# An attention graph layer on one core: table and projection stages joined, and another order of SyncE's requests in the fused stage

## The edit

Outside the fused stage the tables and the projections share one set of tiles and no longer have a stage border between the loads of the one and the work of the other. The first batch of x and the weights are loaded, and the first batch normalised, while the tables are made. Each edge list has its own semaphore, so that the tables begin with the destinations alone. The penalties (pens) are computed at the start of the projections' VectorE work, and the stores of pens and of the 18 small pieces of lines go out among the projections' stores. In the fused stage the request for the second pair of destinations moves from ahead of the chunk's rows to behind the request for ef_raw.

```diff
@@ build
-        edge_tables(nc, t, src, dst, edge_type, edge_weight, dstrow_d, pens_d, line_d, src_d, rel_d, norm_d, past_d)
+        p = projection_tiles(nc)
+        edge_tables(nc, t, p, x, wq, wk, wv, src, dst, edge_type, edge_weight, dstrow_d, src_d, rel_d, norm_d, past_d)
...
@@ edge_tables, SyncE
+            load_edges(0, dst, dst_i, dst_in)
+            load_batch(sp, p, x, 0)
+            load_edges(1, src, src_i, src_in)
+            load_edges(2, edge_type, typ_i, typ_in)
+            load_edges(3, flat_w, nrm_f, nrm_in)
+            for i, m in enumerate((wq, wk, wv)):
+                sp.dma_start(p["w"][:, :, i * D:(i + 1) * D], m.rearrange("(c p) n -> p c n", p=P)).then_inc(p["w_in"], 16)
...
+            load_batch(sp, p, x, 1)
...
-            sp.wait_ge(pens_ready, ST)
-            sp.dma_start(pens_d[0:full * P, :].rearrange("(c p) e -> p c e", p=P), pens[:, 0:full, :]).then_inc(stored, 16)
-            sp.dma_start(pens_d[full * P:TSTEPS, :], pens[0:TSTEPS - full * P, full, :]).then_inc(stored, 16)
-            sp.wait_ge(lines_ready, 1)
-            for h in range(H):
...
@@ edge_tables, VectorE
+            dve.wait_ge(p["std_ready"], 1)
+            nc.vector.reciprocal(p["rstd"][:, :, :], p["std"][:, :, :]).then_inc(p["rstd_ready"], 1)
+            dve.wait_ge(p["rstd_ready"], 1)
+            for j in range(B):
+                nc.vector.tensor_scalar(p["xn"][:, j, :], p["xin"][:, j, :], p["mv"][:, j, 0:1], p["rstd"][:, j, :],
+                                        ALU.subtract, ALU.mult).then_inc(p["xn_ready"], 1)
...
-            done(nc.vector.memset(pens[:, :, :], -BIG))
-            for st in range(ST):
...
@@ node_projections, SyncE
             stores(0)
-            load(2)
+            load_batch(sp, p, x, 2)
+            full = TSTEPS // P
+            sp.wait_ge(pens_ready, ST)
+            sp.dma_start(pens_d[0:full * P, :].rearrange("(c p) e -> p c e", p=P), pens[:, 0:full, :]).then_inc(p["stored"], 16)
+            sp.dma_start(pens_d[full * P:TSTEPS, :], pens[0:TSTEPS - full * P, full, :]).then_inc(p["stored"], 16)
+            store_lines(0, H // 2)
...
@@ attend, SyncE
                     if is_step(U * m + U):
                         load_dsts(m + 1, 0)
-                        load_dsts(m + 1, 1)
                     if v % 2 == 0 and is_chunk(2 * i + v // 2 + 1):
                         load_idx(2 * i + v // 2 + 1, (v // 2 + 1) % 2)
                     if v % 2 == 1 and is_chunk(2 * i + v // 2):
...
                         load_chunk(2 * i + v // 2, quads)
                     if is_quad(m + 3):
                         load_ef(m + 3)
+                    if is_step(U * m + U):
+                        load_dsts(m + 1, 1)
                     if is_quad(m + 1):
                         store_mlp(m + 1)
```

More of the change, by code:

```diff
@@ L96, in build @@
         t["one"] = sb("t_one", [P, 1])
-        edge_tables(nc, t, src, dst, edge_type, edge_weight, dstrow_d, pens_d, line_d, src_d, rel_d, norm_d, past_d)
+        p = projection_tiles(nc)
+        edge_tables(nc, t, p, x, wq, wk, wv, src, dst, edge_type, edge_weight, dstrow_d, src_d, rel_d, norm_d, past_d)
         with ExitStack() as att_ctx:
             att = att_ctx.enter_context(nc.sbuf_tensor("att", [P, BLOCKS, H, HD1], F32, side="right"))
-            with nc.sbuf_tensor("q", [P, BLOCKS, D], F32) as q:
-                node_projections(nc, t, q, att, x, wq, wk, wv, kv_d)
+            with nc.sbuf_tensor("q", [P, BLOCKS, D], F32, side="right") as q:
+                node_projections(nc, t, p, q, att, x, kv_d, pens_d, line_d)
                 attend(nc, t, q, att, edge_attr, w1, b1, w2, b2, kv_d, mlp_d, dstrow_d, pens_d, line_d, src_d)
@@ L133, in phase, with projection_tiles, load_batch, edge_tables @@
     return ctx, sb, ps, sem
-def edge_tables(nc, t, src, dst, edge_type, edge_weight, dstrow_d, pens_d, line_d, src_d, rel_d, norm_d, past_d):
-    ctx, sb, ps, sem = phase(nc)
+B = 7
+BATCHES = BLOCKS // B
+X_LOADS = 2
+ST = -(-TSTEPS // P)
+assert BATCHES * B == BLOCKS
+def projection_tiles(nc):
+    ctx, sb, ps, sem = phase(nc)
+    p = {"phase": (ctx, sb, ps, sem)}
+    p["w"] = sb("w_qkv", [P, 2, 3 * D])
+    p["xin"] = sb("xin", [P, B, D])
+    p["stats"] = sb("stats", [P, B, 6])
+    p["mv"] = sb("mv", [P, B, 2])
+    p["std"] = sb("std", [P, B, 1])
+    p["rstd"] = sb("rstd", [P, B, 1])
+    p["xn"] = sb("xn", [P, B, D])
+    p["dstrow"] = sb("dstrow", [P, ST, 2, P], BF16)
+    p["drow"] = sb("drow", [P, ST, GE])
+    p["pens"] = sb("pens_all", [P, ST, PENS], BF16)
+    p["lines"] = sb("lines", [1, CH, LINE])
+    p["w_in"] = sem("w_in")
+    p["x_in"] = sem("x_in")
+    p["stats_ready"] = sem("stats_ready")
+    p["mv_ready"] = sem("mv_ready")
+    p["std_ready"] = sem("std_ready")
+    p["rstd_ready"] = sem("rstd_ready")
+    p["xn_ready"] = sem("xn_ready")
+    p["stored"] = sem("late_stored")
+    p["pens_set"] = sem("pens_set")
+    return p
+def load_batch(sp, p, x, i):
+    wait(sp, p["xn_ready"], B * i)
+    last = isinstance(i, int) and i == BATCHES - 1
+    full = B - 1 if last else B
+    rows = x[bass.ds(i * (B * P), full * P), :].rearrange("(j p) d -> p j d", p=P)
+    sp.dma_start(p["xin"][:, 0:3, :], rows[:, 0:3, :]).then_inc(p["x_in"], 16)
+    sp.dma_start(p["xin"][:, 3:full, :], rows[:, 3:full, :]).then_inc(p["x_in"], 16)
+    if last:
+        sp.dma_start(p["xin"][0:LAST_ROWS, B - 1, :], x[(BLOCKS - 1) * P:N, :]).then_inc(p["x_in"], 16)
+def edge_tables(nc, t, p, x, wq, wk, wv, src, dst, edge_type, edge_weight, dstrow_d, src_d, rel_d, norm_d, past_d):
+    ctx, sb, ps, sem = phase(nc)
+    dstrow, drow, pens, lines = p["dstrow"], p["drow"], p["pens"], p["lines"]
     J = -(-GROUPS // P)
@@ L149, in edge_tables @@
         nrm_f = sb("nrm_f", [P, J, GE])
-        dst_f = sb("dst_f", [P, J, GE])
-        src_f = sb("src_f", [P, J, GE])
-        rel_f = sb("rel_f", [P, J, GE])
+        dst_f = dst_i[:, :, :].bitcast(F32)
+        src_f = src_i[:, :, :].bitcast(F32)
+        rel_f = typ_i[:, :, :].bitcast(F32)
         first_dst = sb("first_dst", [P, J])
@@ L171, in edge_tables @@
         minus = sb("minus", [1, GE])
[L172 to L176, removed]
         blkf = sb("blkf", [1, TSTEPS])
@@ L181, in edge_tables @@
         whole = sb("whole", [1, TSTEPS])
-        lines = sb("lines", [1, CH, LINE])
         base = sb("base", [1, CH, 1])
@@ L189, in edge_tables @@
         consts = sem("consts")
-        loaded = sem("loaded")
-        cast = sem("cast")
+        dst_in = sem("dst_in")
+        src_in = sem("src_in")
+        typ_in = sem("typ_in")
+        nrm_in = sem("nrm_in")
+        dst_cast = sem("dst_cast")
+        src_cast = sem("src_cast")
+        rel_cast = sem("rel_cast")
         link = sem("link")
@@ L203, in edge_tables @@
         whole_ready = sem("whole_ready")
-        pens_ready = sem("pens_ready")
-        lines_ready = sem("lines_ready")
         past_ready = sem("past_ready")
         stored = sem("stored")
-        LOADS = 4 * 3
         block = ctx.enter_context(nc.Block())
@@ L231, in _, with load_edges @@
         def _(sp):
-            sp.wait_ge(pads_set, 4)
-            for flat, to in ((dst, dst_i), (src, src_i), (edge_type, typ_i), (flat_w, nrm_f)):
+            def load_edges(n, flat, to, landed):
+                sp.wait_ge(pads_set, n + 1)
                 a, b = FULL_J * P * GE, FULL_GROUPS * GE
[L235 to L247, removed]
+                sp.dma_start(to[:, 0:FULL_J, :], flat[0:a].rearrange("(j p e) -> p j e", p=P, e=GE)).then_inc(landed, 16)
+                sp.dma_start(to[0:REST, FULL_J, :], flat[a:b].rearrange("(p e) -> p e", e=GE)).then_inc(landed, 16)
+                sp.dma_start(to[REST:REST + 1, FULL_J, 0:TAIL], flat[b:E].rearrange("(a e) -> a e", a=1)).then_inc(landed, 16)
+            load_edges(0, dst, dst_i, dst_in)
[5 more added lines that the diff above has]
+                sp.dma_start(p["w"][:, :, i * D:(i + 1) * D], m.rearrange("(c p) n -> p c n", p=P)).then_inc(p["w_in"], 16)
             sp.wait_ge(past_ready, 1)
@@ L251, in _ @@
                 sp.dma_start(past_d[:, FULL_J * P:GROUPS].rearrange("a p -> p a"), past[0:PADROWS, FULL_J:FULL_J + 1]).then_inc(stored, 16)
-            sp.wait_ge(pens_ready, ST)
-            sp.dma_start(pens_d[0:full * P, :].rearrange("(c p) e -> p c e", p=P), pens[:, 0:full, :]).then_inc(stored, 16)
-            sp.dma_start(pens_d[full * P:TSTEPS, :], pens[0:TSTEPS - full * P, full, :]).then_inc(stored, 16)
-            sp.wait_ge(lines_ready, 1)
-            for h in range(H):
[L257 to L262, removed]
+            load_batch(sp, p, x, 1)
+            sp.wait_ge(turned_taken, 4)
+            sp.dma_start(src_d, t_src[:, :]).then_inc(stored, 16)
+            sp.wait_ge(turned_taken, 8)
+            sp.dma_start(rel_d, t_rel[:, :]).then_inc(stored, 16)
+            sp.wait_ge(turned_taken, 12)
+            sp.dma_start(norm_d, t_norm[:, :]).then_inc(stored, 16)
+            full = TSTEPS // P
```

(143 more changed lines are left out.)

## The program it belongs to

```python
h = jnp.maximum(_layernorm(x), 0.0)
Q, K, V = [(h @ W).reshape(n, H, HD) for W in (Wq, Wk, Wv)]
score = jnp.einsum('ehd,ehd->eh', Q[dst], K[src]) / np.sqrt(HD)
score = score + jax.nn.relu(efeat @ W1 + b1) @ W2 + b2
m = jax.ops.segment_max(score, dst, num_segments=n)
ex = jnp.exp(score - m[dst])
denom = jax.ops.segment_sum(ex, dst, num_segments=n)
out = jax.ops.segment_sum((ex / denom[dst])[:, :, None] * V[src], dst, num_segments=n)
x = x + out.reshape(n, D) @ Wo + bo
h = jnp.maximum(_layernorm(x), 0.0)
msg = einsum('nf,rfo->rno', h, weight)[rel_type, src] * norm
gate = sigmoid(einsum('nf,rf->rn', h, gate_weight[..., 0]))[rel_type, src][:, None]
x = x + jnp.maximum(jax.ops.segment_sum(msg * gate, dst, num_segments=n), 0.0)
```

## The kernel as it stood

| what | value |
|---|---|
| median of the runs | 6394.54 us |
| the profiled execution | 6412.27 us, span 6410.4 us |
| TensorE (PE) busy | 4813.9 us, 75% |
| VectorE (DVE) busy | 3426.8 us, 53% |
| ScalarE (ACT) busy | 3311.7 us, 52% |
| GpSimd (POOL) busy | 3263.4 us, 51% |
| projections, 102.5 to 259.7 us | PE busy 140.36 of 157.20 us, granted clock 0.94 |
| fused stage, 330 to 3100 us | PE busy 2543.68, ACT 2100.20, DVE 2288.97 of 2770.00 us, granted clock 0.99 |

### One profiled run, no edit

One profiled execution on the slowest core, in us unless ns is written; L12 is line 12 of the kernel. 1 busy time (PEld: TensorE's weight loads), 2 busy tenths in 40 slices (PEclk: granted clock), 3 DMA queues, 4 the chain that ended last, 5 costly groups with the idle time before them and its releaser, 6 DMA issues. The chain is left out here.

```text
span 6410.4 us, 106393 instructions
## 1 busy us (share of the span) xinstructions
PE 4813.9 (75%) x19812; PEld 2885.6 (45%) x19813; DVE 3426.8 (53%) x7946; ACT 3311.7 (52%) x8031; POOL 3263.4 (51%) x3311
## 2 busy tenths in 40 slices
PE   5799999999999999999799999444544444554554
PEld 3455555555555555555544444233333333333333
DVE  3278888888888888888833333222222222222223
ACT  1377777777777777777544443333222222223222
POOL 0155655555555555556500000666666666666665
PEclk8899999999999999999999999666666666666666
DMA  3467777777777777677544444333322233333233
GB/s 91 149 177 200 200 198 200 198 199 198 199 199 197 197 198 201 192 198 201 163 152 143 139 142 141 91 90 87 86 85 84 87 88 87 87 86 88 85 87 111
DMA packets 581917, 929.48 MB, mean 145 GB/s; under 512 B 116173, under 2 KB 418399, under 8 KB 581856
## 3 DMA queue, kind: packets, MB, share of 16 engines
q0 software_dynamic: 208384, 648.75, 36.0%
q1 hardware_dynamic: 373472, 280.04, 14.7%
HBM read 795.60 MB, written 132.88 MB: 145 GB/s over the span
## 5 line engine op out<-in xcount | busy, mean ns | idle before, releaser
L919 POOL DMA_INDIRECT kv_rows<-kv_d,idx x1664 | 1711.4, 1028 | 1204.3 <-PE sums L1094 653.7
L1677 PE MATMUL m_sums<-m_rows,m_oh 128*128 x3328 | 1190.8, 516 | 1211.8 <-issue 942.4
L1614 POOL DMA_INDIRECT m_rows<-msg_d,m_idx x1568 | 1500.3, 957 | 911.9 <-issue 446.8
L1658 ACT ACTIVATE m_rows<-m_rows,m_norm 128x256 f32<-128x256 f32 x1568 | 710.7, 500 | 1687.1 <-DMA m_rows<-msg_d,m_idx 1625.8
L1677 PEld LDWEIGHTS m_sums<-m_rows,m_oh 128*128 128x128 f32 x3328 | 803.8, 257 | 1599.2 <-issue 1475.4
L1700 DVE TENSOR_TENSOR agg<-agg,m_sums 128x256 f32 x832 | 350.1, 421 | 1722.2 <-DMA kv_rows<-kv_d,idx 869.3
L1094 PE MATMUL sums<-kv_rows,onehot 128*128 128x264 f32 x3328 | 951.7, 409 | 75.4 <-ACT onehot L976 48.4
L1055 PE MATMUL p_q<-q,pickT 128*128 x3328 | 891.2, 391 | 45.9 <-DVE prod L1144 17.4
L1094 PEld LDWEIGHTS sums<-kv_rows,onehot 128*128 128x128 f32 x3328 | 572.8, 192 | 484.7 <-issue 343.6
L939 ACT ACTIVATE hid<-p_hid,b1s 128x512 f32<-128x512 f32 x784 | 496.3, 684 | 545.6 <-PE p_hid L1035 305.4
L1055 PEld LDWEIGHTS p_q<-q,pickT 128*128 128x128 f32 x3328 | 624.7, 193 | 215.0 <-issue 126.2
(11 more groups left out here) (184 smaller groups left out, 4005.1 us busy)
## 6 DMA issues: line engine op xcount, KB each, us to landing
msg_d<-msg SPq DMA_DIRECT2D x196, 512.0 KB, 3.2
dsts<-dstrow_d SPq DMA_DIRECT2D x416, 128.0 KB
ef_raw<-in_edge_attr_dram SPq DMA_DIRECT2D x195, 256.0 KB
kv_rows<-kv_d,idx POOLq DMA_INDIRECT x1664
m_rows<-msg_d,m_idx POOLq DMA_INDIRECT x1568
kv_d<-kvo SPq DMA_DIRECT2D x49, 260.0 KB
pens<-pens_d SPq DMA_DIRECT2D x104, 96.2 KB
emlp<-mlp_d SPq DMA_DIRECT2D x104, 64.0 KB
```

Of the source, the lines that this page charges most:

```text
L919: pool.indirect_dma_start(rows[:, u, k, :], None, kv_d[:, :], bass.IndirectOffsetOnAxis(idx[:, half, c:c + 1], 0)).then_inc(gathered[u], 16)
L1614: pool.indirect_dma_start(rows[:, u, k, :], None, msg_d[:, :], bass.IndirectOffsetOnAxis(idx[:, u // HALF, c:c + 1], 0)).then_inc(gathered ...
L1658: last = nc.scalar.activation(rows[:, u, k, :], rows[:, u, k, :], ACT.Copy, scale=norm[:, bass.ds(2 * g + k, 1)])
L1677: last = nc.tensor.matmul(sums[u % BANKS][:, 0:D], onehot[:, u % HOTS, k, :], rows[:, bass.ds(slot, 1), k, :].rearrange("p a d -> p (a d)" ...
```

## A guess before measuring

It took each fused-stage quad to be bound by a loop of hidden layer, its result, next transpose and next request, lengthened by the late pair. Sum: 6394.5 - 50 + 294, about 6640 us; range 6450 to 6840.

## On the chip

The kernel now needs 8.9% more time.

The changed kernel takes 6964.87 us, the median of 10 runs (6939.15 to 6975.68); the kernel before took 6399.74 us in the same comparison. The ratio is 1.0886, with a 95% interval of 1.0865 to 1.0906: slower by 565 us.

The account below looks back on a forecast made before the run.

Parts of the forecast that it names:

- The start: Ahead of the fused stage: TensorE's idle 45 us before the projections goes, projections begin 45 to 50 us earlier; gain 50 us.
- The inherited wait: Fused stage: second pair's request waits behind ef_raw for a transpose; pair lands about 2012.3, ScalarE waits some 3 us per quad.
- What is left, 1.5 us: Fused stage: efT's end, about 2014.0, against TensorE's want at 2012.5; 1.5 us recurs in each of 196 quads, 294 us.
- The size of the late pair: Fused stage: the second pair of destinations coming late costs 294 us over 196 quads.
- The chunk's rows: Fused stage: the rows come earlier, but nobody waited long for them; no gain counted.

## Afterwards

### Why the prediction was wrong

The main cause of the outcome is one request. SyncE asks for the second pair of destinations behind the request for edge features, and this one waits for a transpose on TensorE that starts just ahead of the moment at which ScalarE wants the pair. With that request alone put back the kernel took 6462.70 us where the kernel before took 6495.50 on the same chip; with it in place it took 565 us more than before. Some 320 to 400 us of the loss in the fused stage are the late pair itself. The rest is TensorE's clock, which was lower behind the standstills that the late pair brought; this the forecast had left out.

**The start: right, and a little less than forecast.** The forecast was that the idle 45 us of TensorE ahead of the projections would go, for a gain of 50 us. The fused stage began 46.8 us earlier in the trace, and without the moved request the change gained 38 us (ratio 0.9942, 0.9920 to 0.9965).

**The inherited wait: right in mechanism, too short in size.** The forecast had the pair land some 3 us after ScalarE wanted it, in every quad. ScalarE waited 4.6 us a quad (902.1 us in 195 places). The sum had put 2.9 us from the request to its reader, where the row that it went by gives 263.41 - 260.09 = 3.32 at the start of the stage; in the quad sampled in the middle it took 4.02. ScalarE also wanted the pair sooner, 1.8 us behind the start of the transpose and not 2.3. That it is the wait, and not the 256 KB of edge features ahead of the pair, was shown by a kernel that makes the same wait first and then asks for the pair ahead of them: it still took 1.0575 of the time before, against 1.0818 for the change on the same chip. With the pair asked for ahead of the wait, but behind the chunk's rows, the time was 0.9914 of before. The Trainium skill, on the page "DMA: Bandwidth & Descriptors", section "Anatomy of one DMA — SWDGE (gpsimd) path", says that "any semaphore wait happens on the issuing sequencer before dispatch". The trace agrees: between 400 and 3500 us SyncE stood 1892.6 us at ef_raw's request waiting for TensorE, and the request for the pair came only behind it.

**The step that failed: "What is left, 1.5 us".** The forecast took the 3 us, set against it the slack of TensorE (1.66 us between the end of ScalarE's copy of the turned edge features, efT, and the matmul that reads it), and counted 1.5 us a quad, 294 us in 196 quads, with every matmul as long as before. The fused stage grew by 614.6 us, 3.1 us a quad. What was left out is TensorE's clock. TensorE now stands still in the quad while it waits for efT. In the quad sampled the granted clock was 0.61 for some 3 us behind the standstill, against 1.00 ahead of it, and in that stretch the matmuls called sums took 2.13 us where 1.16 is usual; over the whole stage the clock was 0.90 instead of 0.99. With five useless matmuls a quad put into the wait, ScalarE's wait stayed (845.1 us) and the clock held at 0.99 over the stage, and the kernel took 1.0444 of the time before instead of 1.0818 to 1.0886: filling the wait gave back 239 to 283 us, after paying for the extra matmuls.

**The size of the late pair: near, in part by luck.** What remained with the wait filled, against the kernel with the pair put back, was 322 us, 1.6 us a quad. On average over 170 quads of the traces of the changed kernel and the one before, the matmul that reads efT started 2.06 us later behind the transpose, some 400 us in 196 quads. The forecast's 294 us came that near because two misses partly cancel: efT's end moved by 4.0 us on average and not by 3.2, but the slack was 2.0 us on average where the one quad read had 1.66. With 2.06 us in place of 1.5 the forecast's sum comes to about 6750 us; the 215 us that are still missing are about what the traces show behind that matmul, 1.14 us a quad or some 220 us, which the filled wait took away.

**The chunk's rows: nothing seen.** The forecast was that nobody waited long for them, so that asking for them earlier gains nothing. In the trace of the kernel before, the waits for two of these rows, emlp and pens, come to 36 us in the whole execution. With the pair behind the rows but ahead of ef_raw the ratio was 0.9914 (0.9898 to 0.9931), with the old order 0.9942 (0.9920 to 0.9965); a difference between the two isn't shown.

### What to carry to other kernels

In a queue that one engine issues in order, a request takes over every wait of the requests ahead of it; before moving one back, look up when the wait ahead of it ends and when its own reader wants it, over several turns of the loop and not one. When a change makes TensorE wait in every turn of a loop, price the matmuls behind the wait at the clock that the trace shows after such a standstill, not at that of the tuned loop. Two changes made in one step have to be measured apart: here 38 us gained at the start were covered by some 600 lost in the loop.

### What the runs showed of the hardware

A standstill of 1.78 us of TensorE ahead of the small network's first layer (p_hid), in the sampled quad, was followed by a granted clock of 0.61 over the next 3.3 us, and the kernel's fused stage as a whole ran at 0.90 instead of 0.99. Matmuls that nobody needs, 2.4 us of them in the quad sampled, made the kernel faster by 239 to 283 us, though they put the wanted matmul off a little (p_hid at 2016.12, efT ready at 2015.50). A request of 128 KB for destinations took 3.32 us from its issue to the start of its reader at the start of the stage, and 4.0 to 4.2 us in two quads from the middle of the stage.
